# Attention with a gated feed-forward on one core: value products of two consecutive items issued together

**Trace summary.** How to read it: one execution, slowest core, us unless ns; L and a number is a source line. 1 busy time by engine, 2 the same in 40 slices (tenths; PEclk the granted TensorE clock), 3 DMA queues, 4 the chain that set the end, 5 groups by cost and what they waited for, 6 DMA issues and landing times.

```text
span 1731.2 us, 30376 instructions
## 1 busy us (share of the span) xinstructions
PE 1633.9 (94%) x11436; PEld 783.6 (45%) x11436; DVE 1095.3 (63%) x1917; ACT 932.0 (54%) x1917; POOL 1078.6 (62%) x585
## 2 busy tenths in 40 slices
PE   6699999777999999999999999999999999999986
PEld 5455555333444544444454444444444444443432
DVE  6644444256877877777787767677766777675022
ACT  4333333214566667566666757575666556564640
POOL 1132233004679487577948757795879487987956
PEclk9899999997999999999999999999999999999998
DMA  7144453517101211310121132115122322211225
GB/s 273 48 132 139 154 172 119 141 55 165 29 29 47 70 42 29 98 35 29 37 74 41 35 99 83 47 32 159 53 65 80 92 77 66 70 41 62 79 81 182
DMA packets 122435, 145.47 MB, mean 84 GB/s; under 512 B 11328, under 2 KB 88640, under 8 KB 122304
## 3 DMA queue, kind: packets, MB, share of 16 engines
q1 hardware_dynamic: 122304, 143.70, 27.4%
HBM read 85.73 MB, written 57.67 MB: 83 GB/s over the span
## 4 chain that ended last, share of the span: by engine, by line
PE 68%; POOL 5%; DVE 1%; DMA 1%; issue 1%; ACT 1%; SPq 0%; POOLq 0%; ACTq 0%
PE o_ps L1039 15%; PE mx_ps L370 14%; PE st_ps L1003 13%; PE ff_ps L1104 8%; PE ff_ps L1088 7%; PE mx_ps L1057 4%; POOL acc L1240 3%; PE mx_ps L1073 3%; PE st_ps L1006 2%; PE mx_ps L372 2%; PE mx_ps L1053 1%; DVE mx L378 1%; DMA qc<-qk_split 1%; DMA gt<-gate 1%; POOL y L1260 1%
## 5 line engine op out<-in xcount | busy, mean ns | idle before, releaser
L378 DVE TENSOR_REDUCE mx<-mx_ps 128x1 f32<-128x512 f32 (+2 forms) x1232 | 716.3, 607 | 220.6 <-PE mx_ps L370 141.5
L1167 ACT ACTIVATE w<-st_ps 128x512 f32<-128x512 f32 (+1 forms) x1152 | 597.1, 571 | 414.7 <-PE st_ps L1003 225.5
L1240 POOL TENSOR_TENSOR acc<-acc,w 128x2048 f32<-128x2048 f32 x136 | 616.3, 4532 | 5.0
L370 PE MATMUL mx_ps<-kb,qc 96*128 96x512 f16 (+2 forms) x1232 | 422.3, 352 | 12.7 <-DMA qc<-qk_split 11.8
L1003 PE MATMUL st_ps<-qc,kb 98*128 98x512 f16 (+3 forms) x1280 | 353.2, 350 | 12.5 <-ACT w L1167 12.5
L1039 PE MATMUL o_ps<-w,vq 128*32 128x512 f32 (+3 forms) x2560 | 294.1, 541 | 0.0
L1246 POOL TENSOR_TENSOR s_tl<-q,s_hd 128x256 f16<-128x256 f32 x160 | 107.6, 674 | 244.9 <-ACT s_hd L1196 244.7
L370 PEld LDWEIGHTS mx_ps<-kb,qc 96*128 96x128 f16 x1232 | 118.2, 97 | 219.3 <-DVE mx L378 117.4
L1088 PE MATMUL ff_ps<-xf,fc_T 128*128 128x256 f16 x1280 | 189.6, 272 | 0.0
L1003 PEld LDWEIGHTS st_ps<-qc,kb 98*128 98x128 f16 x1280 | 115.5, 98 | 159.9 <-ACT w L1167 93.6
L1240 POOL TENSOR_TENSOR acc<-w 128x2048 f32<-128x2048 f32 x24 | 108.8, 4531 | 56.1 <-PE mx_ps L1057 54.7
(11 more groups left out here) (149 smaller groups left out, 1899.8 us busy)
## 6 DMA issues: line engine op xcount, KB each, us to landing
xin<-in_L_attn_X SPq DMA_DIRECT2D x8, 1024.0 KB, 6.6
qk_split<-qk_head SPq DMA_DIRECT2D x64, 128.0 KB
qk_split<-qk_tail SPq DMA_DIRECT2D x64, 128.0 KB
v_split<-v SPq DMA_DIRECT2D x32, 256.0 KB, 5.2
qc<-qk_split SPq DMA_DIRECT2D x32, 256.0 KB, 3.9
kb<-qk_split SPq DMA_DIRECT2D x8, 1024.0 KB, 8.4
vq<-v_split SPq DMA_DIRECT2D x16, 512.0 KB, 7.3
xf<-xf_split SPq DMA_DIRECT2D x16, 512.0 KB, 3.5
```

What stands on the lines that cost most here:

```text
L370: last = nc.tensor.matmul(bank[:, 0:w], q[0:96, h, i * P:(i + 1) * P], k[0:96, h, 0:w], start=True, stop=c != g)
L378: return nc.vector.tensor_reduce(mx[:, k % 2, c, JT * h + i:JT * h + i + 1], bank[:, 0:w], AX.X, ALU.max)
L1167: nc.scalar.activation(w32[:, n % W_RING, h, 0:cols], st_ps[:, (HQ * n + h) % 3, 0:cols], ACT.Exp, scale=SCALE).then_inc(s_exp, 1)
L1240: nc.gpsimd.tensor_tensor(acc[:], first[:], w32[:, n % W_RING], ALU.add).then_inc(s_add, 1)
```

**Timings so far.**

| what | before |
|---|---|
| time, median of 3 runs | 1735.74 us (1734.92 to 1735.82) |
| time of the profiled execution | 1733.02 us |
| its span | 1731.2 us |
| PE busy | 1633.9 us, 94% |
| DVE, ACT, POOL busy | 1095.3, 932.0, 1078.6 us (63%, 54%, 62%) |
| chain that ended last, share of PE | 68%, of which `o_ps` L1039 15% |
| value products, MATMUL L1039 | x2560, 294.1 us busy, mean 541 ns |
| row maxima, DVE TENSOR_REDUCE L378 | x1232, 716.3 us busy, mean 607 ns |
| exponentials, ACT L1167 | x1152, 597.1 us busy, mean 571 ns |
| sums, POOL `acc` L1240 | x160, mean 4.53 us |

**Task.**

```python
xn = _layernorm(x)                                   # (2, 2048, 512)
# attention on xn, which is normalised again with ln_g, ln_b
scores = einsum('bhqd,bhkd->bhqk', Q, K) / sqrt(32)  # causal, 16 heads
s = einsum('bhqk,bhkd->bhqd', softmax(scores), V) ... @ Wo + bo
h = square(relu(einsum('bsd,hd->bsh', xn, ternarize_weight(w_fc))))
g = silu(einsum('bsh,dh->bsd', h, ternarize_weight(w_proj)))
out = x + s * g
```

**Modification.** A table `SECOND` marks every item that stands at an odd place in its query group (counted from 0). At such a step the value products of the item before and of this item are issued one behind the other; at a step of an even place they are left out, except at a group's last item, which is always at an even place and is issued in its own step, as before. The order of everything else is unchanged; the rounds use the same three banks in both kernels.

```diff
@@ -733,6 +733,7 @@
 MAXIMA_END = {step_of_round(LAST_ROUND[k]): k for k in range(2, GROUPS_Q)}
 GROUP_START = {FIRST[k]: k for k in range(GROUPS_Q)}
+SECOND = [(n - FIRST[ITEMS[n][0]]) % 2 == 1 for n in range(N)]
 GROUP_END = {LAST[k]: k for k in range(GROUPS_Q)}
@@ -1140,7 +1141,9 @@
                         scores(n + LAG, 1)
                     for r in rounds_at(n, 3):
                         maxima(r)
-                    if 0 <= n < N:
+                    if 0 <= n < N and SECOND[n]:
+                        weighted(n - 1)
+                    if 0 <= n < N and (SECOND[n] or n in GROUP_END):
                         weighted(n)
                     if n in GROUP_END:
                         denominators(n)
```

**Effect.** The edit cost 0.67% of the run time.

The changed kernel takes 1748.22 us (median of 4 runs, 1747.07 to 1749.35), against 1735.78 us for the kernel before in the same comparison: a ratio of 1.0067, 95% interval 1.0055 to 1.0079. It is slower by 0.7%, where 1712 us, faster by 1.4%, had been predicted: the forecast had the wrong sign.

The account below looks back on a forecast made before the run. TensorE, busy for all of a 100 us window, was taken to set the attention stage's time. Saving 128 passages of 0.23 us, 29 us, gives 1706 us; 6 us given back to waits makes 1712 us, range 1702 to 1727 us.

Parts of the forecast that it names:

- TensorE bounds the stage, so what it saves comes off the end: Attention stage: TensorE, busy all 100 us of a window, sets the time; its savings come off almost fully without new waits.
- A joint saves 0.23 us, 128 of them 29 us: Value products: one passage in and out costs about 0.23 us; removing 128 saves 29 us, giving 1706 us.
- Three banks absorb most of the uneven rhythm, and 6 us are given back: Short steps: VectorE's reductions barely fit, not beside a reciprocal; a few tenths in 50 or so steps cost 6 us.
- ScalarE stood at nothing in the sum: Attention stage: ScalarE was read as 62.80 us of work in a 100 us window; the sum has no term for it.
- the remote case: Short steps all hit the maxima or score banks: 0.3 us for each of 128 pairs, 38 us, 1744 us; slower had 0.07.
- The weight loads of the rounds wait on VectorE 129 times already, hidden behind matmuls: Kernel before, rounds' weight loads: they already wait on VectorE's reductions 129 times, so far hidden behind matmuls.

**Why the prediction was wrong: the price of the uneven rhythm.**

The main cause: with the value products of two items issued together, every second step lost them, and in these short steps TensorE ran into ScalarE, VectorE and GpSimd. Against 29.0 us saved on TensorE stand 38.9 us more of gaps in its stream, that is of time by which a matmul starts later than the undisturbed distance behind the one before (27.4 us in the attention stage before, 66.3 us after). When in both kernels the exponentials and GpSimd's sums are cut to half of their columns and the reductions for the row maxima to 128 columns, the same change makes the kernel 24.0 us faster (1700.09 against 1724.10 us) instead of 12.4 us slower.

In the following a burst is the value products of one item, a joint two bursts one behind the other, and a round one matmul of scores for the row maxima.

- **TensorE bounds the stage, so what it saves comes off the end.** The first half is right for the kernel before: PE was busy for 100.00 us of a 100 us window. The second had a condition, that no new wait appears, and it did not hold: in the same window of the changed kernel PE is busy for 97.72 us.
- **A joint saves 0.23 us, 128 of them 29 us.** Right. Two bursts together take 1.86 us instead of 2 x 1.00 us, with one entry of 0.09 us less; over the stage that is 17.5 + 11.5 = 29.0 us. With a round put back between the two bursts in 73 of the 128 pairs the kernel took 1760.91 us, 12.7 us more: 16.9 us of TensorE time, less 3.0 us of gaps.
- **Three banks absorb most of the uneven rhythm, and 6 us are given back.** This is the step that failed. The mechanism was named, its size was not: 38.9 us in place of 6. The estimate counted one engine, VectorE, and only its steps with a reciprocal. By the gaps, VectorE's part is 12.6 us (7.9 to 20.5), ScalarE's 18.9 us (16.3 to 35.2), and the feed-forward's, mostly behind GpSimd, 7.3 us (3.1 to 10.4).
- **ScalarE stood at nothing in the sum.** It was read as 62.80 us of work in 100 us, a comfortable mean, and its banks were named only in the remote case. But scores come in pairs, and without value products between two steps four of them meet three banks within about 1.3 us, against exponentials of 0.54 us each in sequence. With the exponentials cut to half of their columns the changed kernel took 1740.62 us, 7.6 us less; with the reductions of the rounds cut to 128 columns 1737.08 us, 11.1 us less. Neither cut alone brings it below the kernel before (1736.79 us in that comparison).
- **GpSimd was not looked at.** In the longest groups it runs sums of 4.5 us and square tails of 0.66 us without a pause, and TensorE before the change already met the last tail almost on time (a gap of 0.29 us). What TensorE gains on that stretch it loses in front of this tail: the gap is 1.12 us now.
- **The way in which it could end slower** was a wait of 0.3 us in each of the 128 pairs, at the banks of the maxima or of the scores, and gave 1744 us at a chance of 0.07. The direction and two of the three partners were right. That the size agrees too (38.9 us / 128 = 0.30 us per pair) is in part chance: the gaps are no even 0.3 us, and GpSimd is among them. From 500 to 1600 us the changed kernel has 125 gaps of more than 0.012 us, together 38.6 us, and 40 of at least 0.3 us make 26.6 us of it; most of these stand at places that repeat from quad to quad. The kernel before has 17 gaps there, 6.7 us in all.
- **The weight loads of the rounds wait on VectorE 129 times already, hidden behind matmuls.** This reading was wrong. Three rows of the kernel before, in order of time, show what such a wait is:

```profile
921.49 0.42 DVE L378 TENSOR_REDUCE mx<-mx_ps 128x1 f32<-128x256 f32 x1 [0.34 <-PE mx_ps L372]
922.68 0.16 PEld L1039 LDWEIGHTS o_ps<-w,vq 128*32 128x32 f32 x8 [0.43 <-issue]
923.68 0.10 PEld L370 LDWEIGHTS mx_ps<-kb,qc 96*128 96x128 f16 x1 [0.84 <-DVE mx L378]
```

The last load is put down with a wait of 0.84 us for VectorE. But the reduction that freed its bank, that of three rounds earlier, ended at 921.91 us; from 922.84 to 923.68 us the load stood behind the burst of value products. From 500 to 1600 us 153 weight loads of rounds follow on an idle time of over 0.15 us. At 137 of them the bank had been free before the idle time began, and all 137 stand behind value products or sums; the other 16 waited for VectorE, 3.7 us in all. In the changed kernel 45 waited for it, 17.8 us in all, while the row of the view went down from 100.0 us in 129 places to

```profile
PEld mx_ps L370 <- DVE mx L378: 39.4, 67, 1.1
```

So that row was no sign of the danger. What tells it is the time from the end of the instruction that frees a bank to the start of the round that needs it. In the kernel before it was 1.57 us in the median and under 0.5 us for 54 of 1103 rounds; in the changed kernel it is 1.20 us, and under 0.5 us for 173 rounds.

The Trainium skill, in "Perfetto Trace Analysis", section "Identifying the Most-Contended Engine", uses occupancy to find the bottleneck among VectorE, ScalarE and GpSimd, and warns that for TensorE the busy share of matmuls is not a good measure of how close one is to the roofline (the most that the engine could do), because pipelined matmuls look smaller in the trace. The trace bears the caution out: from 500 to 1600 us the time without an open matmul record, PE's waits, sums to 20.1 us in the changed kernel, the gaps from start to start to 38.6 us. The runs add that at 75% and 63% occupancy VectorE and ScalarE can still return more than the saving (31.5 us of gaps against 29.0 us), once the order of work bunches their input. The Trainium skill, "PSUM — Partial Sum Buffer", section "Specifications (TRN2)", counts 8 banks in a partition. This kernel's tensors take all of them (3 for scores, 3 for rounds, 1 for value products, 1 for the feed-forward), so a deeper ring for one partner means a shallower one elsewhere; that division was not tried.

Moving rounds does not repair it: with one round taken from each short step into the long one behind it, the gaps ahead of rounds fell from 20.5 to 10.6 us, those ahead of scores rose from 35.2 to 55.0 us, and the kernel took 1756.92 us. The rounds and the value products keep the scores apart.

**What to carry to other kernels.**

On an engine that is always busy, an expensive instruction burst also works as spacing for the engines that it feeds: before taking it out of a step, price the step that is left against each partner's work in that step, bank by bank, and not against its mean share. A weight load that is reported as waiting behind a long burst tells nothing of the slack; measure it from the end of the instruction that frees the bank to the start of the matmul that needs it. A control that lightens the partners in both versions separates what a reordering saves from what its rhythm costs, and gives an estimate of what a better balance could bring (here 24 us).

**What the runs showed of the hardware.**

- Passing between full-width half-precision matmuls and four 128x32 float32 ones costs TensorE 0.09 us on the way in and about 0.14 us on the way out: isolated bursts of 8 records take 1.00 us, two together 1.86 us, and splitting 73 pairs again cost 16.9 us of TensorE time, 0.23 us each.
- A reduction from PSUM over 512 columns takes VectorE 0.69 us, and a reciprocal of 128 columns in float32 0.94 us: the reciprocal is as costly to the banks as one round and a third.
- TensorE's busy share hides small delays: PE's rows of waits from 500 to 1600 us sum to 20.1 us in the changed kernel, while the gaps from start to start in the same stretch sum to 38.6 us.
- A full-width weight load behind a burst of eight 128x32 float32 matmul records starts only when the burst is through: 0.84 us after the burst's last load in the place shown (922.84 to 923.68 us), though its bank had been free since 921.91 us, and with a free bank in 137 places of the kernel before.
